# Query layer of a graph network: softmax rows of the second block moved from partitions 32-39 to 64-71, with another timetable

## What was changed

The softmax rows of a pair's second block move from partitions 32-39 to 64-71 (`HSEL`, `B8`, `R8`, `R8R`, and the rows of the mask `MC` that are loaded). The operations on softmax rows span `QR` = 72 partitions instead of 40, in the products over them on TensorE too. The carry of the running sum gets a column of `CAR` of its own. The lags and lengths of `PACE["l2"]` are others: the four lanes were 0, 182, 273 and 364 into a window of 551, and are 0, 198, 396 and 599 into a window of 795.

```diff
-HR = 101
+HR, QR = 101, 72
-    "l2": ((0, 182, 273, 364),
-           (51, 1, 2, 37, 11, 1, 6, 6, 9, 1, 10, 44, 1, 1, 13, 6, 3, 4, 2, 3, 7, 7, 5, 39, 10, 1,
-            29, 1, 24, 4, 18, 6, 16, 2, 5, 2, 23, 3, 16, 2, 27, 5, 7, 12, 17, 18, 29, 1, 2, 1)),
+    "l2": ((0, 198, 396, 599),
+           (16, 2, 4, 1, 10, 17, 7, 12, 9, 2, 2, 82, 9, 12, 12, 6, 2, 15, 13, 20, 39, 1, 11, 41, 1,
+            3, 47, 1, 6, 11, 4, 1, 1, 8, 22, 5, 52, 4, 2, 2, 40, 30, 24, 10, 9, 43, 33, 27, 47,
+            18)),
-        B8 = sb("B8", [64, 128])
-        HSEL = sb("HSEL", [128, 40])
+        B8 = sb("B8", [QR, 128])
+        HSEL = sb("HSEL", [128, QR])
-                loads12(P2, i, l, q, own_x2, SAME, FIRST, NEGP, 32)
+                loads12(P2, i, l, q, own_x2, SAME, FIRST, NEGP, 64)
-            where_zero(B8[:, :], [[-32, 2], [-1, 8], [0, 8]])
+            where_zero(B8[:, :], [[-64, 2], [-1, 8], [0, 8]])
-                t = HSEL[HALF[half], 32 * half:32 * half + 8]
+                t = HSEL[HALF[half], 64 * half:64 * half + 8]
-                yield from pe(P, i, l, "vc", lambda l: mm(PA[l][0:40, 0:W], HSEL[:, :], H[l][:, :]))
+                yield from pe(P, i, l, "vc", lambda l: mm(PA[l][0:QR, 0:W], HSEL[:, :], H[l][:, :]))
-                    mm(PA[l][:, 0:W], B8[0:40, :], RW[l][0:40, W:2 * W])
-                    return mm(PB[l][:, 0:W], B8[0:40, :], RW[l][0:40, 0:W])
+                    mm(PA[l][:, 0:W], B8[:, :], RW[l][0:QR, W:2 * W])
+                    return mm(PB[l][:, 0:W], B8[:, :], RW[l][0:QR, 0:W])
-                yield from pe(P, i, l, "drec", lambda l: mm(PA[l][:, 0:W], B8[0:40, :], SQ[l][0:40, :]))
+                yield from pe(P, i, l, "drec", lambda l: mm(PA[l][:, 0:W], B8[:, :], SQ[l][0:QR, :]))
...
-                yield from each(P, i, l, "logit", on(SQ, 40), on(PA, 40), ACT.Copy, scale=float(H2) ** -0.5)
+                yield from each(P, i, l, "logit", on(SQ, QR), on(PA, QR), ACT.Copy, scale=float(H2) ** -0.5)
...
-            R8, R8R = (slice(0, 32), slice(32, 40)), (slice(0, 8), slice(32, 40))
+            R8, R8R = (slice(0, 64), slice(64, QR)), (slice(0, 8), slice(64, QR))
-                n = 40
+                n = QR
-                yield from scans(P, i, l, "exp", ("den0", "den1"), "den2", 3, on(Y), on(RW), on(RW, 128, W), R8, R8R)
+                yield from scans(P, i, l, "exp", ("den0", "den1"), "den2", 4, on(Y), on(RW), on(RW, 128, W), R8, R8R)
```

More of the change, by code:

```diff
@@ L1232, in layer2 @@
                 yield from each(P, i, l, "qk", on(WD), on(PA), ACT.Copy)
-                yield from each(P, i, l, "logit", on(SQ, 40), on(PA, 40), ACT.Copy, scale=float(H2) ** -0.5)
-                yield from each(P, i, l, "dw", lambda l: RW[l][0:40, :], lambda l: RW[l][0:40, :], ACT.Exp)
-                yield from each(P, i, l, "s1", on(SQ, 40), on(Y, 40), ACT.Ln, bias=v["tiny"][0:40, :])
-                yield from each(P, i, l, "dln", on(SQ, 40), on(SQ, 40), ACT.Exp, scale=-1.0)
+                yield from each(P, i, l, "logit", on(SQ, QR), on(PA, QR), ACT.Copy, scale=float(H2) ** -0.5)
+                yield from each(P, i, l, "dw", lambda l: RW[l][0:QR, :], lambda l: RW[l][0:QR, :], ACT.Exp)
+                yield from each(P, i, l, "s1", on(SQ, QR), on(Y, QR), ACT.Ln, bias=v["tiny"][0:QR, :])
+                yield from each(P, i, l, "dln", on(SQ, QR), on(SQ, QR), ACT.Exp, scale=-1.0)
                 yield from each(P, i, l, "xr", on(XS), on(PB), ACT.Identity, bias=v["bskip"])
```

## The program it belongs to

```python
q = (x @ Wq + bq).reshape(n, H, DH)          # H = 8 heads, DH = 8
k = (x @ Wk + bk).reshape(n, H, DH)
v = (x @ Wv + bv).reshape(n, H, DH)
e = (edge_attr @ We + be).reshape(-1, H, DH)
ke = k[src] + e
ve = v[src] + e
logits = (q[dst] * ke).sum(-1) / jnp.sqrt(jnp.float32(DH))
m = segment_max(logits, dst)
p = jnp.exp(logits - m[dst])
denom = segment_sum(p, dst)
alpha = p / (denom[dst] + 1e-16)
out = segment_sum(alpha[:, :, None] * ve, dst)
x_r = x @ Wskip + bskip
g = sigmoid(concatenate([out, x_r, out - x_r]) @ Wbeta)
out = g * x_r + (1.0 - g) * out
# then a norm over all nodes, and a leaky relu
```

## Baseline

| what | value |
| --- | --- |
| median of 3 runs | 6386.23 us (6379.41 to 6388.45) |
| the profiled execution | 6379.6 us, span 6377.9 us |
| granted TensorE clock, mean over the span | 0.925 |
| busy over the span: PE, DVE, ACT, POOL | 83%, 74%, 58%, 75% |
| query layer, first and last scan of `XD<-MA,CAR,H` | 3786.0 and 4928.6 us |
| PEclk in slices 14 to 23 of 40 (2073 to 3667 us) | 9 in each |
| PEclk in slices 25 to 31 (3827 to 4943 us) | 7, 8, 7, 7, 7, 7, 7 |

### Profiler output for the unedited kernel

The page is one execution under the profiler, slowest core; times in us unless marked ns, Lnnn a source line. Parts: engine busy times, 40 slices in busy tenths (PEclk is TensorE's granted clock), DMA queues, the critical chain, the costliest instruction groups (busy, mean ns, idle before and its releaser), DMA issues.

```text
span 6377.9 us, 82404 instructions
## 1 busy us (share of the span) xinstructions
PE 5303.7 (83%) x14469; PEld 2387.8 (37%) x14469; DVE 4696.0 (74%) x7174; ACT 3719.4 (58%) x6456; POOL 4754.7 (75%) x3807
## 2 busy tenths in 40 slices
PE   3888989986997888988889857777777789788887
PEld 2444444443443333333333323333333344333433
DVE  2666666664785888888888848888888444478886
ACT  1888888885664344444444424444444677688886
POOL 4888888878887888888888638766762688877777
PEclk9999999998998999999999977877777899899998
DMA  2777777778775222222222124555553799965553
GB/s 52 183 185 185 186 186 186 189 173 145 147 147 109 47 49 47 49 51 51 50 48 48 35 64 124 131 133 131 137 126 98 170 216 217 211 136 113 115 118 68
DMA packets 1003348, 774.30 MB, mean 121 GB/s; under 512 B 708340, under 2 KB 910768, under 8 KB 1003195
## 3 DMA queue, kind: packets, MB, share of 16 engines
q1 hardware_dynamic: 813594, 611.76, 40.0%
q0 software_dynamic: 189600, 161.13, 13.3%
HBM read 417.82 MB, written 354.40 MB: 121 GB/s over the span
## 4 chain that ended last, share of the span: by engine, by line
PE 37%; DVE 17%; SPq 17%; issue 13%; ACT 9%; POOL 3%; DMA 3%; DVEq 1%; ACTq 0%; POOLq 0%
PE PA L873 21%; PE PB L873 13%; SPq L473 10%; ACT SQ L1126 5%; SPq L458 4%; DVE XD L1400 3%; SPq L461 2%; DVE MX L1400 2%; DMA UN<-MB 1%; DVE H L1400 1%; PE PA L958 1%; POOL TILE L720 1%; POOL MAPV L736 1%; DVE RW L1426 1%; DVE Y L1400 1%
## 5 line engine op out<-in xcount | busy, mean ns | idle before, releaser
L720 POOL DMA_INDIRECT TILE<-T,MAPV x800 | 1074.4, 1343 | 464.4 <-issue 360.6
L1126 ACT ACTIVATE SQ<-SQ 128x500 f32<-128x500 f32 (+2 forms) x1800 | 1091.7, 616 | 108.6 <-DVE SQ L1469 67.9
L1126 ACT ACTIVATE SQ<-PA,VEC 128x500 f32<-128x500 f32 x950 | 638.3, 672 | 478.2 <-PE PA L873 360.8
L839 POOL DMA_INDIRECT out<-ROWS,SCATI x400 | 530.7, 1327 | 219.8 <-issue 118.2
L736 POOL DMA_INDIRECT BIG<-T,MAPV x400 | 488.3, 1221 | 250.4 <-issue 250.4
L873 PE MATMUL PA<-SQ,AVG 128*128 128x500 f32 x1200 | 644.4, 624 | 22.4 <-ACT SQ L1126 20.2
L736 POOL DMA_INDIRECT BIG<-x,DSTI x400 | 505.9, 1265 | 183.0 <-issue 121.3
L873 PE MATMUL PA<-XD,WALL 128*128 128x500 f32 x1000 | 552.9, 637 | 74.5 <-DVE XD L1400 43.6
L736 POOL DMA_INDIRECT MAPV<-MAP,SRCI x400 | 517.2, 1293 | 123.6 <-issue 121.3
L736 POOL DMA_INDIRECT BIG<-x,SRCI x400 | 504.5, 1261 | 122.0 <-issue 122.0
L767 POOL DMA_INDIRECT MAP<-MAPV,SCATI x400 | 498.7, 1247 | 122.0 <-issue 116.5
(11 more groups left out here) (282 smaller groups left out, 11913.7 us busy)
## 6 DMA issues: line engine op xcount, KB each, us to landing
T<-ROWS SPq DMA_DIRECT2D x150, 448.0 KB
MA<-MASKS SPq DMA_DIRECT2D x400, 125.0 KB
T<-ROWS SPq DMA_DIRECT2D x300, 112.0 KB
XD<-xT SPq DMA_DIRECT2D x200, 125.0 KB
XG<-BIG POOLq DMA_DIRECT2D x50, 500.0 KB, 4.9
XN<-H SPq DMA_DIRECT2D x200, 125.0 KB
UN<-MB SPq DMA_DIRECT2D x200, 125.0 KB
MB<-MASKS SPq DMA_DIRECT2D x200, 125.0 KB
```

The lines of the kernel that those rows point to most:

```text
L720: g.indirect_dma_start(tile[l][0:TE, c:c + cols], None, table, bass.IndirectOffsetOnAxis(index(q * J2 + h * J + j), 0)).then_inc(P.got[l], 16)
L839: g.indirect_dma_start(out, bass.IndirectOffsetOnAxis(SCATC(q * J2 + h * J + j), 0), ROWS[l][0:TE, c:c + D], None, bounds_check=N - 1, oob ...
L1126: a.activation(o(l), in_(l), f, **kw).then_inc(P.s[l], 1)
```

## Timing with the edit

Run time went up by 0.76%.

| what | before | after |
| --- | --- | --- |
| median of 3 runs | 6386.23 us | 6433.98 us (6430.98 to 6434.34) |
| ratio, 95% interval | 1 | 1.0076 (1.0053 to 1.0099) |
| the profiled execution | 6379.6 us, span 6377.9 us | 6433.98 us, span 6432.2 us |
| first to last scan `XD<-MA,CAR,H` of the query layer | 3786.0 to 4928.6: 1142.6 us | 3795.7 to 4974.4: 1178.7 us |

The change made the kernel slower by 47.75 us. Of the page after, these lines matter: the span, the clock in slices and the instruction transfers (queue, kind: packets, MB, share). The page before has `q14 instruction: 134, 1.09, 0.1%`.

A forecast was written before the change was run, and what follows sets the result against it. VectorE was taken as the fullest engine, its own work of 81 us per 92.0 us turn the floor. Saving 6 us in each of 12.5 turns gave 75 us: 6386 - 75, about 6310 us, range 6230 to 6395.

The forecast's parts named there:

- the even spacing of the lanes: Query layer: with the wider products, expected to bring the clock up sooner; no separate size given.
- 6 us off each of 12.5 turns: Query layer: gain taken per 92.0 us turn of the four lanes, 75 us in all.
- Wider rows cost nothing by themselves: Query layer: 72 rows instead of 40 add nothing on VectorE, ScalarE or TensorE, since time goes by 500 columns.
- They bring the clock up sooner: TensorE, query layer: wider products lift the clock from 1.2 GHz; 11 us of chain at full clock would save 5.5 us.
- the growth of the mask transfers: Query layer: only mask transfers of 8 rows' worth grow, off the path.
- the whole 11 us of low-clock products: Chain of one turn: products of 2.03, 3.65 and 5.37 us at 1.2 GHz; full clock would save 5.5 us.
- without a pause: TensorE, query layer: clock already low after idle gaps, staying low while TensorE works through the chain's products uninterrupted.
- A slower end would come from carried scans behind work that waits: Query layer: lanes a quarter turn apart cost 4 us more per turn, 6435 us; slower given 0.15.

## Looking back

### Why the prediction of a gain was wrong

The prediction was 6310 us (6230 to 6395): the wider products and the even spacing of the lanes were to bring TensorE's clock up sooner, which was to take 6 us off each of 12.5 turns. Measured were 6433.98 us, 47.75 us slower than before.

**The main cause.** The new timetable moved VectorE's loop for the query layer to a place in its instruction stream where every jump back to the loop's start fetches code again. VectorE idles there 10 times, 41.0 us in all, and a turn takes 96.4 us instead of 92.0. Shifting the loop with 48 semaphore increments that nothing waits for took this away: a turn is 92.3 us again, and the time fell from 6433.98 to 6376.82 us (ratio to before 0.9993, from 1.0076); shifting the loop of the old kernel with 12 of them made that one as slow, 6428.61 us against 6382.90, with 10 idles of 34.8 us in all. The instruction transfers go with it: 4 in 800 us of the layer where it is fast, 44 or 45 where it is slow. The old kernel with the new timetable and without the wider rows has the loss too, 6443.02 us. It is not that the code lies later: the loop is slow where it ends 10 or 11 instructions later than in the old kernel, and fast where it ends 57 later. The idles themselves are 41.0 of 57 us in the one and 34.8 of 46 us in the other; of the 57, 8 lie outside the query layer, and how the rest is lost behind the idles wasn't isolated. That the idle is time for fetching code is read from the instruction transfers, which come and go with it; no row ties one transfer to one idle.

The Trainium skill, "Runtime: NRT & Kernel Launch", section "Instruction fetch mechanics", says that an engine's instruction memory is refilled in blocks of 256 instructions, holds two of them on most engines, and that a taken branch to a block that isn't there stalls until it is fetched. By that rule a loop of about 300 instructions fits where it touches two blocks and refetches in every turn where it touches three, and which of the two happens depends, for a given length, only on where it begins. The trace agrees: the same loop costs nothing or about 4 us per jump, by its place alone. Against the old kernel's loop, the compiled programs have the changed one 15 instructions later at its start and 10 at its end, the same shifted by 48 increments 62 and 57, and the old one shifted by 12 increments 11 and 11. With blocks of 256, all four come out, two blocks touched in the fast kernels and three in the slow ones, only if a border lies in the ten places behind the old loop's end. The borders themselves are seen in no trace, so this stays the reading that fits.

Point by point:

- *Wider rows cost nothing by themselves*: held. The pair of products over 72 rows takes 1.00 us at 2.4 GHz like the one over 40, and with the rows alone the kernel was not slower but took 6366.79 us against 6382.90. Only the growth of the mask transfers was put too small, at 8 rows' worth: each load of the mask doubled from 62.5 to 125.0 KB, which with the rows alone cost nothing that shows.
- *They bring the clock up sooner*: right in kind, too large in size. With the rows alone the clock of the layer went from 0.78 to 0.80, and the time by ratio to 0.9975 (0.9966 to 0.9985), 16 us. I had put 6 us on a turn, 75 us for 12.5 turns; 16 us are 1.3 us per turn. I took the whole 11 us of low-clock products on the chain as if they could run at 2.4 GHz, but they come behind idle gaps of PE (3.77, 1.09 and 0.83 us in one turn with the rows alone), and the wider rows leave those gaps where they were. Nor does PE work through them without a pause, as I read it: ahead of the last six products it waits 0.77 us for ScalarE.
- *The even spacing of the lanes helps* (0, 198, 396 and 599 in a window that is 796, the sum of its lengths, and not 795): not borne out. With 72 rows and no refetching, the new timetable took 6376.82 us and the old one 6366.79; the intervals of their ratios touch (0.9983 to 1.0003 and 0.9966 to 0.9985), so 10 us is a rough size. It raised the clock, 0.84 against 0.80, but VectorE waits for a ScalarE exponential instead (34.5 us of 800, where the old order has 23.5 us for PE and 17.5 us for ScalarE).
- *A slower end would come from carried scans behind work that waits, 4 us per turn, 6435 us*: the number met the measured time, but not by its cause. The 4 us were assumed, not read from a row, and without the refetching the new order, whatever waits it has, ends at the old kernel's time. That the number came so close is luck.

Two steps of the sum failed. The first gives the sign: it had terms for products, waits and clock, and none for what a reordered instruction stream does at its loop's branch, which measured 57 us. The second is its one term of gain, 6 us per turn. Without the refetching the change took 6376.82 us against 6382.90, 0.5 us per turn, so the forecast of 75 us would have failed then too. The products did speed up as hoped, six of them from 5.37 us on the chain to between 2.53 and 3.59, but a turn stayed at 92.3 us against 92.0: time saved in products is not time saved in the turn while VectorE then waits for another engine. Parts by ratio, rough because each ratio has an interval of 0.001 to 0.0023 either way: rows 0.9975, timetable 0.9993/0.9975 = 1.0018, code refetched 1.0076/0.9993 = 1.0083.

### What to carry to other kernels

A change of instruction order or count also moves the loops of an engine in its code. Before judging a new order, look for idle with no releaser right at the loop's branch and for a jump in instruction transfers; a few dozen filler instructions ahead of the loop, or in the old kernel as many as bring its loop to the new place, separate the order from its place. Products on the chain that run at half clock are worth their full gain only if no other wait takes their place: here six of them got up to 2.8 us shorter, and the turn did not.

### What the runs showed of the hardware

- One jump back in VectorE's loop of about 300 instructions costs nothing visible or about 4 us (41.0 us in 10, 34.8 us in 10 in the old order), by the loop's place alone; 49 more transfers of 8 KB over the run (183 against 134) tell the two apart.
- In layer 1 (2200 to 3600 us) the kernel before already has 61 such transfers, while VectorE's idle without a releaser is at most 1.8 us at a time there. Which engine they serve, and whether they cost anything, wasn't tried.
- With one order of instructions, products over 72 rows instead of 40 raised the granted clock by 0.02 to 0.03 (0.78 to 0.80, and 0.80 to 0.83 with the other), at the same time per product. Over all runs with the old order the mean over the span was 0.923 to 0.928 with 40 rows and 0.927 to 0.931 with 72. Which of the products does it, those that contract over 72 rows or the one that writes them, wasn't tried.
